# Attention probabilities normalised before they are turned, and ScalarE takes the shifted half of feed forward's layer norm

**Profile.** One profiled execution on the slowest core, in us unless ns is written; L12 is line 12 of the kernel. 1 busy time (PEld: TensorE's weight loads), 2 busy tenths in 40 slices (PEclk: granted clock), 3 DMA queues, 4 the chain that ended last, 5 costly groups with the idle time before them and its releaser, 6 DMA issues. The chain is left out here.

```text
span 2715.3 us, 76948 instructions
## 1 busy us (share of the span) xinstructions
PE 2252.1 (83%) x28564; PEld 1626.8 (60%) x28564; DVE 1937.3 (71%) x4911; ACT 1453.7 (54%) x4074; POOL 1289.4 (47%) x1351
## 2 busy tenths in 40 slices
PE   2999888999779999999899978999793481997084
PEld 1777685777666777776577766777682251554042
DVE  5777676777665676676777766777686872897982
ACT  2788636888446665665688834888542011333011
POOL 1777515777453333333677713777550172112056
PEclk9999999999889999999899989999996595999577
DMA  2111111111112222221111110111104022001012
GB/s 82 34 39 37 31 40 26 39 38 37 59 39 64 58 57 58 57 57 49 29 38 37 37 51 12 37 38 39 28 1 122 10 42 43 2 2 42 22 29 34
DMA packets 119038, 108.40 MB, mean 40 GB/s; under 512 B 39568, under 2 KB 96912, under 8 KB 117904
## 3 DMA queue, kind: packets, MB, share of 16 engines
q1 hardware_dynamic: 107408, 95.10, 13.7%
q0 software_dynamic: 11264, 8.40, 2.2%
HBM read 27.01 MB, written 12.58 MB: 15 GB/s over the span
## 5 line engine op out<-in xcount | busy, mean ns | idle before, releaser
L728 POOL TENSOR_TENSOR t<-qn,comb 128x512 f32<-128x512 f32 x256 | 321.9, 1280 | 133.9 <-DVE qn L635 133.9
L714 POOL TENSOR_TENSOR t<-t 128x256 f32<-128x256 f32 x256 | 180.8, 728 | 264.7 <-DVE t L584 264.7
L1099 POOL TENSOR_TENSOR qk<-t 128x512 f32<-128x512 f32 x128 | 161.4, 1284 | 300.4 <-issue 277.9
L512 ACT ACTIVATE prob<-psS,negmax 128x128 f32<-128x128 f32 x1024 | 279.3, 392 | 3.5 <-DVE negmax L629 3.4
L593 DVE COPY kRs<-psS 128x512 f32<-128x512 f32 x128 | 88.5, 691 | 214.1 <-PE psS L346 214.1
L1011 DVE TENSOR_TENSOR t<-psF,VA 128x1024 f32<-128x1024 f32 x128 | 155.7, 1218 | 83.2 <-PE psF L841 79.0
L519 ACT COPY probT<-psPO 128x512 f32<-128x512 f32 x256 | 149.0, 583 | 67.0 <-PE psPO L375 65.8
L714 POOL TENSOR_TENSOR qk<-t 128x256 f32<-128x256 f32 x256 | 183.0, 739 | 0.3
L601 DVE TENSOR_REDUCE ss<-sq 128x8 f32<-128x512 f32 x256 | 172.7, 675 | 11.0 <-ACT sq L472 11.0
L584 DVE TENSOR_TENSOR t<-psF,comb 128x512 f32<-128x512 f32 x256 | 173.6, 678 | 6.4 <-ACT sq L472 5.0
L629 DVE TENSOR_REDUCE negmax<-psS 128x4 f32<-128x512 f32 x256 | 164.5, 683 | 8.6 <-PE psS L365 7.0
(11 more groups left out here) (349 smaller groups left out, 6396.4 us busy)
## 6 DMA issues: line engine op xcount, KB each, us to landing
VA<-V SPq DMA_DIRECT2D x256, 130.0 KB, 2.4
VW<-V SPq DMA_DIRECT2D x256, 65.0 KB, 2.2
VW<-V SPq DMA_DIRECT2D x256, 32.5 KB, 1.9
comb<-in_rope_a SPq DMA_DIRECT2D x4, 1024.0 KB, 6.7
yd<-Z SPq DMA_DIRECT2D x8, 512.0 KB, 3.3
H<-Z SPq DMA_DIRECT2D x128, 31.8 KB
WA<-in_wqkv SPq DMA_DIRECT2D x3, 768.0 KB, 4.3
E<-in_ew SPq DMA_DIRECT2D x2, 1024.0 KB, 7.3
```

The lines of the kernel that those rows point to most:

```text
L512: last = nc.scalar.activation(prob[:, q, s, :], psS[:, q, s * P:(s + 1) * P], ACT.Exp, bias=negmax[:, q, s:s + 1])
L714: return nc.gpsimd.tensor_tensor(out[:, a, :, 32 * h:32 * h + 32], x[:, a, :, 32 * h:32 * h + 32], y[:, a, :, 32 - 32 * h:64 - 32 * h], AL ...
L728: last = nc.gpsimd.tensor_tensor(out[:, 1], qn[:, 1], comb[:, u % TPB, x, 1].unsqueeze(1) .to_broadcast([P, HG, HD]), ALU.mult)
L1099: last = nc.gpsimd.tensor_tensor(qk2[:, u % 2, :, :, 32 * h:32 * h + 32], t1[:, :, :, 32 * h:32 * h + 32], t2[:, :, :, 32 - 32 * h:64 - 32 ...
```

**Starting point.**

| | before |
|---|---|
| time, median of 3 | 2716.71 us (2715.61 to 2716.83) |
| the profiled execution's own time | 2717.1 us |
| span of the profile | 2715.3 us |
| PE busy | 2252.1 us (83%) |
| PEld busy (weight loads, overlap PE) | 1626.8 us (60%) |
| DVE busy | 1937.3 us (71%) |
| ACT busy | 1453.7 us (54%) |
| POOL busy | 1289.4 us (47%) |

**Task.**

```python
def _layer(x, wqkv, qs, ksc, wo, lg, lb, w1, b1, w2, b2):
    h = shift_token(x)                      # channels 64..127 come from the token before
    q, k, v = jnp.split(h @ wqkv, 3, -1)    # 8 heads of 64
    q, k = l2norm(q) * qs, l2norm(k) * ksc
    q, k = rotary_xpos(q, k)
    sim = q @ k over a block of 64 and the block before it, masked
    attn = jax.nn.softmax(sim, axis=-1)
    x = x + (attn @ v) @ wo
    h = shift_token(x)
    h = (h - mean(h)) / jnp.sqrt(var(h) + 1e-05) * lg + lb
    a, g = jnp.split(h @ w1 + b1, 2, -1)    # hidden size 341
    return x + (a * gelu(g)) @ w2 + b2

x = x + 0.5 * ffn_layers(layernorm(x))      # 2 layers
x = x + sliding_attention(layernorm(x))
x = x + 0.5 * ffn_layers(layernorm(x))      # 2 layers
# then two mixtures of experts with a linear attention between them
```

**Patch.** In windowed attention the exponentials give their row sums (`accum_out`), VectorE divides the probabilities by them in SBUF, in two halves `normalise(u, 0)` and `normalise(u, 1)`, ahead of the transposes of the probabilities. V becomes the stationary operand of `values`, which writes the output already transposed, so `o_turn` and the old division go. In feed forward the shifted half (channels 64 to 127) of the norm is done by ScalarE as scale and bias, two tables' loads at the start of attention stages go, one load moves ahead of the last norms, and the last groups of tiles become 4, 2, 2.

```diff
 # windowed_attention, TensorE
                     def p0_turn(u):
-                        after(pe, "exp0", u)
+                        after(pe, "norm0", u)
                     def p1_turn(u):
-                        after(pe, "exp1", u)
+                        after(pe, "norm1", u)
                     def values(u):
-                        after(pe, "res", u - 1)
-                        for q in range(2):
-                            for s in range(4):
-                                for blk in range(2):
-                                    r = blk * BQ
+                        after(pe, "oT", u - 1)
+                        for s in range(4):
+                            for blk in range(2):
+                                for q in range(2):
+                                    r, z = blk * BQ, q * HD
                                     v = V if blk else VA
-                                    last = nc.tensor.matmul(psPO[r:r + BQ, 1 + q, s * (HD + 1):(s + 1) * (HD + 1)],
-                                                            probT[:, q, s, r:r + BQ], v[:, u % VRING, 2 * s + q, :],
-                                                            start=True, stop=True, tile_position=(0, r))
+                                    last = nc.tensor.matmul(psP[z:z + HD, 1, s * P + r:s * P + r + BQ], v[:, u % VRING, 2 * s + q, 0:HD],
+                                                            probT[:, q, s, r:r + BQ], start=True, stop=True, tile_position=(0, z))
-                    def o_turn(u):
-                        after(pe, "osb", u)
-                        for c in range(4):
-                            last = nc.tensor.transpose(psP[:, 1, c * P:(c + 1) * P],
-                                                       osb[:, 2 * c:2 * c + 2, :].rearrange("p h d -> p (h d)"), idt[:])
-                        last.then_inc(W["o_turn"], 1)
 # ScalarE
-                    act.preload_act_table_set("natural_log_exp_and_others")
                     def oT_copy(u):
-                        after(act, "o_turn", u)
+                        after(act, "values", u)
                     def exps(u, q):
-                                                        bias=negmax[:, q, s:s + 1])
+                                                        bias=negmax[:, q, s:s + 1], accum_out=rec2[:, q, s:s + 1])
 # VectorE
-                    def reciprocals(u):
...
-                    def normalise(u):
...
+                    def normalise(u, q):
+                        after(dve, f"exp{q}", u)
+                        nc.vector.reciprocal(rec2[:, q], rec2[:, q]).then_inc(W[f"rec{q}"], 1)
+                        after(dve, f"rec{q}", u)
+                        nc.vector.tensor_tensor(prob[:, q], prob[:, q], rec2[:, q].unsqueeze(2).to_broadcast([P, 4, P]),
+                                                ALU.mult).then_inc(W[f"norm{q}"], 1)
                             rotary(i + 2, 0, t1, "q_cos", "q_done")
+                        if inside(i):
+                            normalise(i, 0)
+                        if inside(i + 2):
                             sums(i + 2, 0, "q")
+                        if inside(i):
+                            normalise(i, 1)
+                        if inside(i + 2):
                             k_norm(i + 2)
                             floor(i + 2, 0, "q")
 # sliding_attention, ScalarE
-                    act.preload_act_table_set("natural_log_exp_and_others")
 # feed_forward
-            groups = ((0, 8), (8, 8), (16, 8), (24, 6), (30, 2)) if ends else ()
+            groups = ((0, 8), (8, 8), (16, 8), (24, 4), (28, 2), (30, 2)) if ends else ()
 # feed_forward, ScalarE
+                    def normed(i):
+                        act.wait_ge(F["shift"], gbase + i // 4 + 1)
+                        for t in (2 * i, 2 * i + 1):
+                            last = nc.scalar.activation(H[:, t, 64:128], H[:, t, 64:128], ACT.Identity, bias=tmpb[:, t:t + 1],
+                                                        scale=rstd[:, t:t + 1])
+                        last.then_inc(F["norm_a"], 1)
+                    normed(0)
+                    normed(1)
                     for i in steps:
                         if inside(i):
                             copied(i)
                         if inside(i - 1):
                             gelus(i - 1)
+                        if inside(i + 2):
+                            normed(i + 2)
...
+                    act.preload_act_table_set("natural_log_exp_and_others")
+                    for k in range(3, len(groups)):
                         next_norm(k)
-                    act.preload_act_table_set("natural_log_exp_and_others")
 # feed_forward, VectorE
                     def norm(i):
                         dve.wait_ge(F["rstd"], gbase + i // 4 + 1)
+                        if i % 4 == 0:
+                            ts = slice(2 * i, 2 * i + 8)
+                            nc.vector.scalar_tensor_tensor(tmpb[:, ts], mean[:, ts], -1.0, rstd[:, ts], ALU.mult, ALU.mult
+                                                           ).then_inc(F["shift"], 1)
                         for t in (2 * i, 2 * i + 1):
-                            nc.vector.tensor_scalar(H[:, t, 0:64], Z[:, t, 0:64], mean[:, t:t + 1], rstd[:, t:t + 1],
-                                                    ALU.subtract, ALU.mult)
-                            last = nc.vector.tensor_scalar(H[:, t, 64:128], H[:, t, 64:128], mean[:, t:t + 1], rstd[:, t:t + 1],
+                            last = nc.vector.tensor_scalar(H[:, t, 0:64], Z[:, t, 0:64], mean[:, t:t + 1], rstd[:, t:t + 1],
                                                            ALU.subtract, ALU.mult)
```

More of the change, by code:

```diff
@@ L262, in bass_macaron @@
             "v", "oT", "q_cos", "q_sin", "q_ss", "k_ss", "q_ssm", "k_ssm", "k_norm", "max0", "max1", "rec", "osb", "res",
-            "q_sum", "q_done", "k_rot", "k_done", "va", "vw0", "vw1")}
+            "norm0", "norm1", "rec0", "rec1", "q_sum", "q_done", "k_rot", "k_done", "va", "vw0", "vw1")}
         n_w = {k: 0 for k in W}
@@ L285, in windowed_attention @@
             for name in W:
-                n_w[name] += NT
+                n_w[name] += 0 if name in ("osb", "o_turn", "rec") else NT
             def inside(u):
@@ L389, in values @@
                         pe.wait_ge(W["va"], landed(u))
-                        after(pe, "res", u - 1)
-                        for q in range(2):
-                            for s in range(4):
-                                for blk in range(2):
-                                    r = blk * BQ
+                        after(pe, "oT", u - 1)
[3 more added lines that the diff above has]
+                                    r, z = blk * BQ, q * HD
                                     v = V if blk else VA
-                                    last = nc.tensor.matmul(psPO[r:r + BQ, 1 + q, s * (HD + 1):(s + 1) * (HD + 1)],
-                                                            probT[:, q, s, r:r + BQ], v[:, u % VRING, 2 * s + q, :],
-                                                            start=True, stop=True, tile_position=(0, r))
+                                    last = nc.tensor.matmul(psP[z:z + HD, 1, s * P + r:s * P + r + BQ], v[:, u % VRING, 2 * s + q, 0:HD],
+                                                            probT[:, q, s, r:r + BQ], start=True, stop=True, tile_position=(0, z))
                         last.then_inc(W["values"], 1)
-                    def o_turn(u):
-                        after(pe, "osb", u)
-                        for c in range(4):
-                            last = nc.tensor.transpose(psP[:, 1, c * P:(c + 1) * P],
-                                                       osb[:, 2 * c:2 * c + 2, :].rearrange("p h d -> p (h d)"), idt[:])
-                        last.then_inc(W["o_turn"], 1)
                     def y_mm(u):
                         after(pe, "oT", u)
+                        after(pe, "res", u - 1)
                         for c in range(4):
@@ L448, in _ @@
                             scores(i)
-                        if inside(i - 1):
-                            o_turn(i - 1)
                         if inside(i + 2):
@@ L607, in floor @@
                                                 ALU.max).then_inc(W[x + "_ssm"], 1)
-                    def reciprocals(u):
-                        after(dve, "values", u)
-                        o = psPO[:, 1:3, 0:4 * (HD + 1)].rearrange("p q (s d) -> p q s d", d=HD + 1)
-                        nc.vector.reciprocal(rec2[:], o[:, :, :, HD]).then_inc(W["rec"], 1)
-                    def normalise(u):
[L615 to L619, removed]
+                    def normalise(u, q):
[4 more added lines that the diff above has]
+                                                ALU.mult).then_inc(W[f"norm{q}"], 1)
                     def h_copy(u):
@@ L675, in _ @@
                     rotary(2, 0, t1, "q_cos", "q_done")
```

(35 more changed lines are left out.)

**After the run.** The kernel now needs 4.8% more time.

| | before | after |
|---|---|---|
| time, median | 2716.42 us | 2845.71 us (2841.71 to 2850.30) |
| ratio | | 1.0475, 95% interval 1.0459 to 1.0491 |
| span of the profile | 2715.3 us | 2843.4 us |
| PE busy | 2252.1 us | 2302.1 us |
| DVE busy | 1937.3 us | 2025.8 us |

The kernel is slower by 129 us. From the start of the rotary tables' preparation in an attention layer to the first moments of its feed forward, the four windowed attention stages took 295.90, 293.43, 295.69 and 294.39 us before, and 328.36, 328.09, 329.83 and 329.18 us after: 136 us more in sum. Everything else together became 8 us shorter. Of the 136 us, the traces put 112.6 into the steady turns (28 in each of the four layers), 26.4 into the ends of the layers, from the maxima of the last turn but two on, and take 3.0 off their starts.

A forecast was written before the change was run, and what follows sets the result against it. The prediction took TensorE to pace windowed attention before the change, and VectorE's path from maxima through both divisions and k_norm to k_mm after it: 2716.7 + 90 - 12 = 2795 us, range 2735 to 2870.

The forecast's parts named there:

- some 12 us: Outside the steady turns: a removed table load, feed forward's start and tail and attention's last turns together save some 12 us.
- The loop through k_norm: Windowed attention, maxima through VectorE's divisions and k_norm to k_mm: 4.39 us becomes 4.95 to 5.35, so TensorE waits for k_norm.
- that term: Steady turns of windowed attention: about 0.75 us more a turn over some 120 turns, +90 us.
- the 4.85 of the sum: VectorE's maxima, rotary, two divisions, two sums and k_norm add up to 4.85 us, before waits for exponentials.
- the forecast's 0.9: One division on VectorE: a reciprocal, about 0.3 us, and a 128x512 product, some 0.6 us, so about 0.9 us.
- TensorE alone would allow 7.8 us a turn: Windowed attention: removing o_turn frees up to 0.66 of TensorE's 8.33 us a turn, some 65 us less over 128 turns.
- strongest way to the other side: Windowed attention: VectorE's slack swallows both divisions, TensorE paces the turn at 7.9 us, about 2655 us; chance of faster 0.13.
- Attention's last turns get shorter: Ends of the attention layers: the last turns shorten, as part of some 12 us saved together with feed forward and a table load.

**Why the prediction was right in direction and too small.**

The kernel became slower, from 2716.4 to 2845.7 us. **The cause is the two divisions of the probabilities, which VectorE now does between a tile's maxima and the work that TensorE waits for.** In a turn of windowed attention VectorE takes a tile's maxima, then a rotary product, the first division, a sum, the second division and k_norm (the scaling of the next tile's k). TensorE's k_mm, the multiplication that gives k and opens the next turn, waits for that k_norm, and its transposes of the probabilities, just ahead of k_mm, wait for the divisions. With both divisions taken out, and all else of the change kept, the kernel took 2706.8 us and its turn 8.33 us, the old pace. With them in, the turn is 9.44 us.

The longer steady turns cost 112.6 us in the traces, where the forecast had 90, and the ends of the attention layers 26.4 us, where the forecast had a small gain; the starts of these layers and all the rest gave back 11 us.

- **Was it feed forward, or the table loads?** No. Those parts alone gave 2705.2 us, 11 us faster than before. The forecast was some 12 us, together with shorter last turns of attention. ScalarE's first copy in a later attention layer used to stand behind a table load of 1.28 us and now follows TensorE's first transpose by 0.33 us.

- **The loop through k_norm: right, but not the only path.** The forecast had VectorE go from the maxima to k_mm in 4.95 to 5.35 us instead of 4.39; it was 5.42. With the products done by VectorE in the same order but read by nobody, so that no transpose waits for them, the turn stayed at 9.44 us and k_mm waited 0.87 us for k_norm. So VectorE's added work ahead of k_norm is enough by itself. But the forecast said that TensorE's time turns into waits for k_norm, and in the changed kernel TensorE waited 0.61 us one step earlier, at the second transposes of the probabilities, for the second division; k_norm ended 0.15 us ahead of k_mm. With k_norm moved ahead of both divisions, and GpSimd kept from multiplying beside them, this second path alone held the turn at 9.19 us, and the kernel took 2826.6 us: lifting k_norm gave back 0.25 us of the 1.11.

- **The size of that term was too small.** Forecast: 0.75 us a turn, 90 us. Measured: 1.11 us a steady turn; over the 28 steady turns of the first layer the time between maxima grew by 28.2 us, from 236.0 to 264.2. VectorE's own work from the maxima to the end of k_norm was 4.79 us, near the 4.85 of the sum; in it a division took 0.82 and 0.81 us (from the reciprocal to the start of what follows: 265.60 to 266.42, 267.02 to 267.83), under the forecast's 0.9. The wait for the exponentials was 0.48 us, at the top of the 0.1 to 0.5 that the forecast allowed, and not in the middle: ScalarE's eight exponentials of a turn now each have a read-out of their sum behind them, and come every 0.34 us instead of every 0.27. Two terms were put at nothing: 0.15 us from the end of k_norm to the start of k_mm, and 0.08 us that the rest of the turn, from k_mm to the next maxima, grew by (3.94 to 4.02).

- **"TensorE alone would allow 7.8 us a turn": not what limits the turn.** That step took TensorE's full busy time for the limit and subtracted the removed transposes of the output. With the divisions out, the removed transposes brought nothing at all: 8.33 us. q_mm, TensorE's multiplication for q, then waited 0.25 us for VectorE's rotary product, which comes behind the maxima, and had no other pause. By the traces a second loop, maxima to rotary product to q_mm to k_mm to the next scores, had only 0.03 us to spare before the change, and a fully busy engine hid it. So the "strongest way to the other side", 2655 us if VectorE's slack swallowed the divisions, was not on offer either: taking the divisions out altogether gives 2706.8.

- **"Attention's last turns get shorter": wrong in sign.** From the maxima of the last turn but two to the first moments of feed forward, the first layer took 29.96 us before and 35.82 after. The other three grew by 6.1 to 7.3 us. In these turns little of later tiles' work is left for TensorE, so it stands still while VectorE and ScalarE take maxima, exponentials and divisions (2.2 and 0.7 us ahead of the last two groups of transposes of probabilities). Its clock was at the lower level, 0.50, from 361 to 371 us, and the same twelve small matmuls took 2.72 us where they had taken 1.50. Without the read-outs of the sums those matmuls took 1.50 us again, this stretch 30.95 us, and the kernel 2820.9 us; the four layer ends became 21.4 us shorter, which is most of these 25 us.

- **A clash that the forecast didn't know.** Moving k_norm ahead of the divisions was expected to gain; the kernel took 3006.0 us. GpSimd, released earlier, multiplied in SBUF while VectorE did, and VectorE's second product took 1.64 us instead of 0.69; the turn was 10.75 us. One added wait that kept GpSimd's two products behind VectorE's gave 2826.6 us. In the changed kernel the clash is mild: the product takes 0.71 us on average, and it is GpSimd, with time to spare, that waits (a pair of operations of 1.41 us takes 1.89). It is also why leaving the read-outs out did not shorten the steady turn (9.41 us): the product, 0.35 us earlier, ran into GpSimd and took 1.02 us.

How the product waits fits the lock that the Trainium skill describes in "SBUF — State Buffer", sections "SBUF: two separate sides" and "Who interferes with whom": a VectorE operation with two inputs in SBUF and a GpSimd operation that reads SBUF exclude each other, and the one that starts first holds the ports for its whole instruction. The traces agree with that rule. With the sums left out GpSimd's operation ran from 264.29 to 265.01; VectorE's product, issued at 264.54, ended at 265.56, 0.55 us after that. With k_norm ahead of the divisions GpSimd's operation ended at 274.60, and the product, issued at 273.50, at 275.15, again 0.55 us after. Alone the product takes 0.69 us, so about 0.14 us of its time passes beside GpSimd's operation all the same; in the changed kernel it was issued 0.12 us before GpSimd's operation ended, and took no longer than alone. The same page counts VectorE's tensor_scalar among the operations that can take the shared ports; here a clamp of 128x8 elements took 1.23 us beside GpSimd and 0.16 without it.

What stays open is the clock at a layer's end. With the products written where nobody reads them the kernel took 2836.3 us, 9 us less than the changed kernel at the same steady turn; the layer ends were 12.7 us shorter there and the starts 3.7 us longer, and only one of the four ends kept the higher clock through the small matmuls. But the kernel without divisions had the lower clock there too, 0.50 from 331 to 341 us, and took 2.72 us for the small matmuls, so the clock can fall there without the divisions. Only the pauses before it were read, and no run took the clock apart from the rest. The loop through the rotary product and q_mm is read from traces; no run shortened it.

**What to carry to other kernels.**

A fully busy engine doesn't mean that its work is the only limit: before counting on removed work, follow the next loop through another engine and see how much slack it has; here it had 0.03 us, and four transposes a turn were worth nothing. Work that moves onto another engine has to be placed in that engine's order and priced by what comes behind it, since 1.6 us of added divisions in an engine with 1.8 us of idle time cost 1.1 us a turn. When an operation is moved, ask also what it releases and beside what that will then run.

**What the runs showed of the hardware.**

- An exponential with `accum_out` is followed by a separate read-out on ScalarE; each takes 0.19 to 0.25 us in the trace, but overlaps with the next exponential, so that eight of them add about 0.07 us each (one exponential every 0.34 us instead of 0.27).
- VectorE's product of two operands in SBUF, 128x512 in float32, takes 0.69 us alone, and 1.02 and 1.64 us when it was issued 0.25 and 0.16 us after the start of a GpSimd operation in SBUF; GpSimd's operations are held up in the same way (a pair of 1.41 us took 1.86 to 1.92). VectorE's products that read PSUM, of the same size, stayed at 0.68 us beside GpSimd.
- In the last turn of the first layer, with TensorE idle for 2.2 and 0.7 us ahead of two groups of transposes, its granted clock was 0.50 from 361 to 371 us, and twelve small matmuls took 2.72 us. With pauses of 1.9 and 0.4 us in their place the clock was 0.93 from 358 to 365 us, and they took 1.50.
